# WKV's time mix as two matmuls per projection from scaled weights, in place of VectorE operations, with another order of the work

### Which function is being tuned?

```python
def _shift(x):
    return jnp.concatenate([jnp.zeros_like(x[:1]), x[:-1]], axis=0)
...
xx = _ln(x, ln1_g, ln1_b)
xs = _shift(xx)
k = jnp.einsum('tbc,oc->tbo', xx * time_mix_k + xs * (1 - time_mix_k), Wk)
v = jnp.einsum('tbc,oc->tbo', xx * time_mix_v + xs * (1 - time_mix_v), Wv)
r = jax.nn.sigmoid(jnp.einsum('tbc,oc->tbo', xx * time_mix_r + xs * (1 - time_mix_r), Wr))
wkv = _wkv(-jnp.exp(time_decay), time_first, k, v)
x = x + jnp.einsum('tbc,oc->tbo', r * wkv, Wo)
...
x = x + _L1_attn_ref(xn, ...) + _L1_ffn_ref(xn, ...)
```

### What does the change do?

The mix is linear, so it is moved into the weights. Once, at the end of the fold of the weights, VectorE makes `before_w = W * (1 - mix)` and scales `W` by `mix`, row by row. A projection is then two products that accumulate in the bank: the scaled weights by `xx[1:3]` and `before_w` by `xx[0:2]`. The four VectorE operations of a chunk's `mix` step go, and with them `mixed` and its semaphores; what waited for the third mix now waits for the third projection. `MERGE` is replaced on every engine; the PE string stays 855 steps long, the DVE string goes from 375 to 359. In PE's string, 12 steps of `a` (three chunks of four) stood behind the last `m`; now 16 do (four chunks).

```diff
-            "a": "x1 moments mix wkv0 wkv1", "b": "x2 mix2 vv",
+            "a": "x1 moments wkv0 wkv1", "b": "x2 mix2 vv",
...
 MERGE = {
     "pe":
...
-        "mmmabmbmbffbfabmfbamammmmmmmmbmmfmmfmmbffbfbambmbmabambffafmfmmmmmmbmmmmmmfmbfmfbfabfbababmbbamffmfmmfmmmmm"
-        "bmfbfmmbfmmbfbfbambmbamamaffmfmfmbfffbffbabbbababffaffbfbffbfabfbabababffffbfbffbfbfbabbbaaaffffbfffbffbbb"
+        "mbmmbmbmbmmffmfmmfamamamammfmmfmmmmmmfmfbmfmmmammbmmmabamffmbmmfbfbmmbmmbmbmmmmmmmmfmbfmmbafamabmbammbffb"
+        "ffbmmbmmmmmmfmbffffababababffbffbbfbfffbafababbabffbffbfbfffbafababbabffbffbfbfffbafababbabffbffbfbfbfffbb"
         "bbbffff",
...
-        mixed = sb("mixed", [P, 3, CH])
+
+        before_w = sb("before_w", [P, 3, C])
+        mix_left = sb("mix_left", [P, 3])
...
             def a_zzT(c):
                 act.wait_ge(zzT_psum, at(zzT_psum, c))
-                act.wait_ge(mix, at(mix, c - 1, 3))
+                act.wait_ge(kvr_psum, at(kvr_psum, c - 1, 3))
...
                 act.wait_ge(wkv, at(wkv, c, k_("nd")))
-                act.wait_ge(mix, at(mix, c, 3))
+                act.wait_ge(kvr_psum, at(kvr_psum, c, 3))
...
+                    m = COL["tmk"]
+                    dve.tensor_scalar(mix_left[:, :], colv[:, m:m + 3], -1.0, 1.0, ALU.mult, ALU.add).then_inc(mix_w, 1)
+                    dve.wait_ge(mix_w, 1)
+                    for k, n in enumerate(("wk", "wv", "wr")):
+                        ins = dve.tensor_scalar(before_w[:, k, :], W[n], mix_left[:, k:k + 1], None, ALU.mult)
+                    ins.then_inc(mix_w, 1)
+                    dve.wait_ge(mix_w, 2)
+                    for k, n in enumerate(("wk", "wv", "wr")):
+                        ins = dve.tensor_scalar(W[n], W[n], colv[:, m + k:m + k + 1], None, ALU.mult)
+                    ins.then_inc(mix_w, 1)
...
-            def a_mix(c):
-                dve.wait_ge(xx_ready, at(xx_ready, c))
-                dve.wait_ge(xx_carry, at(xx_carry, c - 1))
-                dve.wait_ge(kvr_psum, at(kvr_psum, c - 1, 3))
-                before = xx[:, 0:2, :].rearrange("p t n -> p (t n)")
-                dif = mixed[:, 2, :]
-                dve.tensor_tensor(dif, xx[:, 1:3, :].rearrange("p t n -> p (t n)"), before, ALU.subtract)\
-                   .then_inc(dif1_done, 1)
-                dve.wait_ge(dif1_done, at(dif1_done, c))
-                for k, n in enumerate(("tmk", "tmv", "tmr")):
-                    dve.scalar_tensor_tensor(mixed[:, k, :], dif, col(n), before, ALU.mult, ALU.add).then_inc(mix, 1)
...
             def a_kvr(c, i):
-                pe.wait_ge(mix, at(mix, c, i + 1))
-                pe.wait_ge(*((xx_ready, at(xx_ready, c)) if i == 0 else (kvr_done, at(kvr_done, c, i))))
-                pe.matmul(AB[:, :], W[("wk", "wv", "wr")[i]], mixed[:, i, :], start=True, stop=True)\
-                  .then_inc(kvr_psum, 1)
+
+                if i == 0:
+                    if c == 0:
+                        pe.wait_ge(mix_w, 3)
+                    pe.wait_ge(xx_ready, at(xx_ready, c))
+                    pe.wait_ge(xx_carry, at(xx_carry, c - 1))
+                else:
+                    pe.wait_ge(kvr_done, at(kvr_done, c, i))
+                pe.matmul(AB[:, :], W[("wk", "wv", "wr")[i]], xx[:, 1:3, :].rearrange("p t n -> p (t n)"),
+                          start=True, stop=False)
+                pe.matmul(AB[:, :], before_w[:, i, :], xx[:, 0:2, :].rearrange("p t n -> p (t n)"),
+                          start=False, stop=True).then_inc(kvr_psum, 1)
```

More of the change, by code:

```diff
@@ L87 @@
     "pe":
[L88 to L92, removed]
@@ L93 @@
-        "pmpmmmbmrpmpmbfmmbfbfbfmbfbmmmammmmffmfafamammmmmmmmmmbmmfffmbfbfbmbmbmmbmbffmfmfmammmamamammfmmffbffmmmbm"
-        "mmmabmbmbffbfabmfbamammmmmmmmbmmfmmfmmbffbfbambmbmabambffafmfmmmmmmbmmmmmmfmbfmfbfabfbababmbamffmfmmfmmmmm"
-        "bmfbfmmbfmmbfbfbambmbamamaffmfmfmbfffbffbabbbababffaffbfbffbfabfbabababffffbfbffbfbfbabbbaaaffffbfffbffbbb"
+        "ppppppppppwpwpwppwwpprwwpppwpppppmmmmpppmpmppmmmmmpmpmmmmppmpmpmmmmpmpmmmmrmpmmpmmmmppmpmpmmmmppmmppmmmmmm"
+        "mpppmpmppmmmmmpmpmmmmppmpmpmmmmppmmpmpmmmmammappamapmfmpmmfmmmmmmbpfpfmfmmammmbppmamarammffmpmpmpmpmmmmffp"
@@ new lines @@
+        "mbpmmmmmbpmpbmmbbbmbmmmmmmfppmpmpffpfpfmbmmmmpmbpmmmbffbfmfmmppbpmpmmmpmpmbbampmpamfafaffmfmpppmmpmmmbmmmm"
+        "mmmmbfffmfmmbmammamamapmbmpmmbmmbmbmbmmmbmmmmmmrbmmpapafamfmmapbpmmpbpmmbmmbfbmpmpmmmbmmmmpbpfmfmmmmppmmpm"
+        "mpfffmfmmpmmpbmmmfmfffmfmmmmmmbpbmmpffbfmbfmmbmmbammamamamfpppmmfpmmmbmmfffmmbpmmapabababffbfmbmbfmmrmmmpb"
+        "mmmmpmmmfmbffffbambammababmmffbffmmbmbmmmmmmmmfbfmmffamfammammammbffbfmmbmfmmbmmbmbmmbmmmmmmfmbfmmmbfffmbm"
+        "mbmmbmbmbmmffmfmmfamamamammfmmfmmmmmmfmfbmfmmmammbmmamabamffmbmmfbfbmmbmmbmbmmmmmmmfmbfffmbafamabmbammbffb"
@@ L96 @@
+        "ffbmmbmmmmmmfmbffffababababffbffbbfbfffbafababbabffbffbfbfffbafabababbffbffbfbfffbafababbabffbffbfbfbfffbb"
         "bbbffff",
     "act":
-        "pppppppppppppprpppppppmpmppmppmmmpmmpmmpmppmpmmmpmmprmpmmmmmmmmmpmpppmmmpmmmppmmpmmppmpmpmmmmpmpmpmppmpamm"
-        "apfmmafpapaamfpmppamfpmmmpamfpmrapmbmmbmfbfbmbabbmfmmmbbbabffmffapappmfpmammmmpbfmbfpmpmmmmpbfppbbpmbbmmmp"
-        "mmpbbpmbbfmmmmpppmpfmampfmmampmpffffapamppfmaapmmfmamffpmmammbmrpmbfpfbmabbmfbbmmbbbmbpffmffaamaamfmmmammf"
@@ L101 @@
[L101 to L105, removed]
+        "pppppppppppppprpppppppmmpmppppmmmpmpmmmpmppmpmmmpmmprmmpmmmpmppmpmmmpmppmmmmpmpppmpmmpmpmmmpmppmpmmmpmppmm"
@@ new lines @@
+        "ammafpapmpfamaapmfmamfmmmpffmfambmpfpmambramaapmapmpffmpammmffpmbmmpmmpbbbbmbbbbmmmfmmpbppfmpffpffmbmpmfpm"
+        "mbmbffbfmbbpmppbbbpmmmpmbafpmpamfafafafpfafppmmpammmmmfmmbmbfffmmabmamfmaamaapmbbmbbambbmbbmprmmmmmbmbfmap"
+        "aafampmfapapbmpmbbambbmbbbfbmpmmmpmmpfmfmpmmpfpmpmffffmmbpfmmbmmfffpfmfmmmfmbpbmbffbfbmbbbmbammfpamafmaaap"
+        "pmfpmafmmmmfffbmbapmafababbabbffbfbbbarmpmfammmpmfmmmbmfbfffafbambbafmabbaabffbfbbmmamfmmfmmmbfbmfmfafamfa"
+        "mfammaabffmfbmabbbmfmbbbmmbmmmfmmbfbmmfmbfffmbbmbbfmbbmbbmmffmfamfamfamamaamfmfmammmfmffmambfbmmamamabaamf"
@@ L106 @@
+        "fbbfmbbabbbmmfbmmmfmmmbfbfmffambafafbbabbmaabbfffbbfammmmfmmbfbfmffafababfabbbaabbffbfbfafbfbffafbafabbfbb"
+        "abbbaabfffaffbfbffafbafabbfabbaabbbbffafffbfbffafbafabbfbbabbbaabffffafbfbfbfffbbbbbfbbbfff",
     "dve":
-        "ppppppwwpwpprpprwrwpwwppwpppppppppprrprpppppppppppaapappfafppaapfapprbrprpbfafffafbffapbfppbfppfpppppfabap"
-        "ffppfappafffapfafabpprbfffpafpbaffafbarfrbafffffbfpafappfappbfffffbfaabapfafappbfaappbfffffafbaafpfbpprfba"
-        "pafffffbfaaffafbafrbrfaffffbffafaaffbfafafbfaabffafbaafbffffafabaffbfaabfffaffafbaffbfaabfffffafbaffafbafa"
@@ L110 @@
-        "fbfffafabaffbfaabfffaffafbaffbfaabfffffafbaffafbffbffffbf",
+        "ppppppwwpwppwwrpprwrwpwpppppppppppprrrpppppppppppppppaappfafafpafabfppffrfpparrapbppppbffbfpfffppffbfpppaa"
+        "ppbffpfapfffaffbfaabpaapprbfbaafrfppabrfapfppbppffffpbfffbppffffffpaapbffafafabfafpffbfaprpabffbfpaafbffff"
+        "afabffbfaafbrfrfffafabffbfbffffffaabfffaafafafbfffbaabffbfaafbffffafabffbfaafbffffafabffbfaabfffffafabffbf"
+        "aabfffffafabffbfaabfffffafabffbfbffffffbf",
     "pool":
-        "pppppsssssssspppppsssssssssssspppgggpgpgagggppapbsssssssssssssssspbpppggggpggaggppgabpgggpbsssssssssssssss"
@@ L113 @@
-        "sappgbggggagggpbgapgggbpggaggbssssssssssssaggggbgagggbgagggbgagggbaggggbgagggbgagggbab",
+        "pppppsssssssspppppsspssssssspssspppggggpgagpggabppssssssssspssspssssbpgpggggapgggpbgagggpbasspsssssssssssp"
+        "ssspbpgggggagpgggbagggpbgagggbassssssssssssbgggggaggggabgggbgagggbaggggbgagggbgagggbab",
     "sp":
-        "ppwwppwwawwwwppwwwwwwwwmppmmmmmmmmmmmmppmmmmmmmmmppmmmmmmmmmmmmmmmmmppmmmmmmmmmmmppmmammmmmppmammmmmmppmmm"
-        "mmmmmmmmfmmmmmmmppmmmmmmmmmmmpmpmmmmmmammmmmpfmpmmmmmmammmmmpmpmmmmmfmmmmmmmammmmmmmmmmfmmmmmmmmmmmpmmmpmm"
@@ L117 @@
-        "mmmfmammmmmmmmmmpmmammmmmfmmmmmmmpammmmmmmmmfmmmmmmmmmammmmfmmmmmmmmammmmmfmmmmmmmammmmmmmmmmmfmmmmmmmammm"
-        "mfmmamfmafafff",
+        "ppwwppwwawwwwwwwwppwwwwmmmppmmmmmmmmmmppmmmmmmmmmmmmppmmmmmmmmppmmmmmmmmmmppmmmmmmmamppmmmmmmmmmmmmammmmmp"
+        "pmmmmmmmmmmmmpmmpmfmmmmmmmmmppmmmmmammpfpmmmmmmmmmmmmammmmmmmmmmmmfmammmmmpmpmmmmmmmmmmmpmmmmmmmfmmmmmmmmm"
+        "mpmapmmmmfmmmmmmmammmmmmmfmmmmmapmmmmmmfmmmmmammmmmmmmmmmmmfmmmmmmmmmmmmammfmmmmmmmmmmammmmmmmmmmmmfmmmmma"
+        "mmmfmamfafafff",
@@ L379, in build @@
         xx_carry = signal("xx_carry")
-        dif1_done = signal("dif1_done")
-        mix = signal("mix_step", 3)
+        mix_w = sem("mix_weights")
         kvr_psum = signal("kvr_psum", 3)
@@ L952, in w_fold @@
                 if e == EXPERTS - 1:
-                    rows = mixed[:, 0, 0:P // 2].bitcast(BF16)
+                    rows = mixed2[:, 0, 2 * P:2 * P + P // 2].bitcast(BF16)
                     three_parts(AB[0:S, P:2 * P], rows[0:S, :], left[:, 2 * P:3 * P], left[:, 3 * P:4 * P], rest)
@@ L1248, in _ @@
```

(2 more changed lines are left out.)

### What did one profiled run look like?

How to read it: one execution, slowest core, us unless ns; L and a number is a source line. 1 busy time by engine, 2 the same in 40 slices (tenths; PEclk the granted TensorE clock), 3 DMA queues, 4 the chain that set the end, 5 groups by cost and what they waited for, 6 DMA issues and landing times.

```text
span 1298.7 us, 18695 instructions
## 1 busy us (share of the span) xinstructions
PE 952.4 (73%) x5819; PEld 787.2 (61%) x5861; DVE 793.8 (61%) x1743; ACT 617.8 (48%) x1166; POOL 425.0 (33%) x596
## 2 busy tenths in 40 slices
PE   3565856778468888886789788887789789456646
PEld 3444746757267776775667767766576676334434
DVE  2262231158437267774187877784877796888795
ACT  1123422446145545653266675644556665455444
POOL 2152152442721351417425323144514311524100
PEclk9677987999789998988789998987999988888689
DMA  7134554664434563543354625534543532100000
GB/s 259 57 95 137 167 172 122 189 183 122 130 97 123 165 201 105 152 149 124 115 155 134 176 80 173 152 111 140 146 130 107 162 93 79 45 20 25 9 9 8
DMA packets 139906, 156.45 MB, mean 120 GB/s; under 512 B 12832, under 2 KB 89120, under 8 KB 139808
## 3 DMA queue, kind: packets, MB, share of 16 engines
q1 hardware_dynamic: 131616, 138.47, 35.5%
q0 software_dynamic: 8192, 16.79, 4.4%
HBM read 120.08 MB, written 35.13 MB: 120 GB/s over the span
## 4 chain that ended last, share of the span: by engine, by line
PE 35%; DVE 20%; issue 19%; ACT 9%; POOL 8%; another core or an unknown queue 7%; DMA 1%; SPq 0%; DVEq 0%; POOLq 0%; ACTq 0%
PE up L1400 6%; PE down L1417 5%; PE mix L1465 3%; PE mix L1450 2%; POOL rs L573 2%; DVE st L935 2%; PE wkv L1429 2%; PE ffn L1503 2%; POOL y_in L635 2%; PE ffn L1494 1%; PE pre L1257 1%; DVE ab L1167 1%; PE pre L1368 1%; DVE x L1113 1%
## 5 line engine op out<-in xcount | busy, mean ns | idle before, releaser
L1400 PE MATMUL up<-xgT,w_s 128*128 128x128 f32 x1344 | 201.5, 298 | 81.0 <-ACT hid L726 38.9
L1400 PEld LDWEIGHTS up<-xgT,w_s 128*128 128x128 f32 x1344 | 184.9, 210 | 102.9 <-issue 84.2
L571 POOL TENSOR_SCALAR rs<-mv 128x4 f32<-128x4 f32 x48 | 15.2, 316 | 593.5 <-DVE mv L939 580.3
L1417 PE MATMUL down<-w_s,hid 128*128 128x128 f32 x1344 | 189.1, 287 | 2.7 <-issue 0.7
L635 POOL DMA_INDIRECT y_in<-expert_out,idx x128 | 135.6, 1060 | 153.3 <-DMA expert_out<-ygs 62.0
L1417 PEld LDWEIGHTS down<-w_s,hid 128*128 128x128 f32 x1344 | 180.8, 204 | 6.6 <-issue 3.7
L726 ACT ACTIVATE hid<-up 128x512 f32<-128x512 f32 x168 | 99.9, 595 | 166.2 <-PE up L1400 113.9
L623 POOL DMA_INDIRECT expert_rows<-xn,idx x128 | 131.6, 1028 | 52.6 <-issue 37.0
L1231 DVE TENSOR_TENSOR hh<-ffn,silu 128x352 f32<-128x352 f32 x64 | 33.3, 520 | 82.2 <-ACT silu L820 43.6
L1450 PE MATMUL mix<-mixed,wck_s 128*128 128x512 f32 x128 | 72.2, 648 | 14.0 <-issue 7.5
L970 DVE TENSOR_TENSOR s_m<-pre,mask_s 128x512 f32<-128x512 f32 x16 | 11.0, 689 | 115.7 <-PE pre L1339 114.5
(11 more groups left out here) (261 smaller groups left out, 2018.0 us busy)
## 6 DMA issues: line engine op xcount, KB each, us to landing
w_s<-w_dram SPq DMA_DIRECT2D x176, 256.0 KB, 3.7
w_s<-up_weights SPq DMA_DIRECT2D x168, 256.0 KB
xgs<-expert_rows SPq DMA_DIRECT2D x42, 256.0 KB
expert_out<-ygs SPq DMA_DIRECT2D x42, 256.0 KB
expert_rows<-relu SPq DMA_DIRECT2D x2, 2560.0 KB, 13.5
xin<-x_dram SPq DMA_DIRECT2D x16, 256.0 KB, 4.6
residual<-r_out SPq DMA_DIRECT2D x16, 256.0 KB
r_in<-residual SPq DMA_DIRECT2D x16, 256.0 KB
```

Of the source, the lines that this page charges most:

```text
L1400: ins = pe.matmul(tile(HB, k), w1_s[:, n % WR, k * P:(k + 1) * P], xgT[:, Q % 2, j, :], start=True, stop=True)
L1417: ins = pe.matmul(tile(YB, j), hid[:, n % 2, k, :], w2_s[:, n % WR, k, :], start=False, stop=(j == NT - 1 and k == FC - 1))
```

### How fast was the old version?

| | before |
|---|---|
| time, median of 3 runs | 1311.51 us (1308.11 to 1319.51) |
| the profiled execution | 1300.52 us, span 1298.7 us, mean granted TensorE clock 0.88 |
| TensorE (PE) busy | 952.4 us, 73% of the span |
| VectorE (DVE) busy | 793.8 us, 61% |
| ScalarE (ACT) busy | 617.8 us, 48% |
| GpSimd (POOL) busy | 425.0 us, 33% |
| chain that ended last, by engine | PE 35%, DVE 20%, issue 19%, ACT 9%, POOL 8% |

### Did it help?

Change in run time: -5.0%.

The kernel after takes 1243.49 us (median of 10 runs, 1239.33 to 1249.06) against 1310.47 us before (10 runs): a ratio of 0.950, 95% interval 0.947 to 0.954, or about 65 us less.

The account below looks back on a forecast made before the run. The prediction took TensorE as fullest while the experts run and VectorE behind them. Its terms, -9 +16 -13, summed to about -6 us on 1310.47 us: likeliest 1305 us, between 1280 and 1332.

Parts of the forecast that it names:

- VectorE's relief in the tail: Behind the experts' last matmul: 2.9 us less VectorE work a chunk gives back some 8 to 10 us over three to four chunks.
- TensorE's products: Before the tail: second products put 38 us on TensorE over about twelve chunks, a third to half showing, 13 to 19 us.
- the order: Up to the last expert step: one more chunk's WKV moved behind it and VectorE feeding TensorE sooner, together 10 to 15 us.
- the fullest engine: While the experts run: TensorE, busy 165 of 200 us against VectorE's 141; behind the experts it was VectorE.
- The tail's own term: In the tail, where scans stand 51.3 us apart: 2.9 us less VectorE work gives back 2 to 3 us a chunk.
- the rival named in the prediction: Up to the experts' end TensorE bounds, nearly all 38 us show; tail gives back 10; near 1335 us; slower by over 1%: 0.27.

### Why was the prediction wrong?

The main cause of the measured 5% is the new order, together with VectorE's mix leaving that order; neither the order nor the new operations gain the 65 us alone. With the old operations the new order took 1274.5 us (0.975 of the time before, 33 us less). In the new order without VectorE's mix and without the second products the kernel took 1238.4 us (0.947, 36 us less again), and the second products bring it to the 1243.5 us of the kernel after (0.950). In the old order the same steps give nothing: without mix and second products it took 0.997 of the time before, and the new operations took 1333.5 us (1.020, 26 us more). The prediction's sum was -9 for VectorE's relief in the tail, +16 for TensorE's products and -13 for the order, about -6 us; the runs put about -36, +5 and -33 us in these places.

**The sum treated the order as a repair.** The prediction credited 10 to 15 us to the new order and to VectorE feeding TensorE sooner, together, as an answer to TensorE's new load. The order alone is worth 33 us with the operations untouched. In the traces it cuts TensorE's idle time from 346 to 313 us (1298.7 less 952.4, and 1271.0 less 957.8). The stretch from the 22nd expert quad to the last goes from 500 to 436 us, with a chunk's WKV work moved behind it, and the tail grows from 195 to 224 us. That one more chunk stands behind the experts was read correctly from the string; that TensorE would also stand idle less ahead of them (91 to 65 us in that stretch), whatever the operations, was not in the sum. Over the whole kernel the wait of the experts' up matmul falls from 81.0 us to 54.4, and the part of it that ends with ScalarE's `hid`, its activation of the up matmul's result, goes from 38.9 to 17.7. Which of the many exchanged steps does this was not tried.

**TensorE's added work was charged to the fullest engine.** The prediction let a third to a half of about 38 us show before the tail, 13 to 19 us. In the new order the 48 second products (49.0 us busy) cost 5 us over the whole kernel, which the noise does not tell from nothing: 1243.5 us with them, 1238.4 us with the product of the predecessor left out (0.950 and 0.947, with overlapping intervals). In the profiled executions the 49.0 us went three ways. The span grew by 1.3 us, TensorE's idle time fell by 22 us, and the rest of its work took 26 us less (967.4 less 49.0, against 944.5), at a granted clock of 0.917 against 0.899. No single wait accounts for the idle time: in front of the projections it fell only from 12.5 to 9.0 us. The clock has two levels, 2.4 and 1.2 GHz, so a clock of 0.98 is nearly all at the upper one. Between the kernel before and the kernel after it moved the same way: in the mixed stretch, where TensorE's idle time fell from 91 to 48 us, it was 0.98 against 0.91, and over the kernel the mean up matmul went from 298 to 286 ns. The Trainium skill, page "TensorE: Matmul & The Clock Gate", section "What's actually happening", says that the slow clock is the default and activity releases it; the trace agrees in direction (0.91 with 91 us idle, 0.98 with 48).

**VectorE's relief was sized for the tail and hardly beyond it.** The prediction gave it 8 to 10 us behind the experts, because VectorE is the fullest engine only there, and ahead of them no more than a share of the 10 to 15 us credited to the order. In the new order the mix cost 36 us (1274.5 us with it, 1238.4 us with neither mix nor second products). A second measurement agrees: with VectorE's old load put back on a scratch tile that nobody reads, beside both products, at 16 places ahead of the scans, the new order took 1282.6 us, 39 us more than the kernel after. Cut at the same quads, the three stretches from 282 us on are longer by 12 us (332 against 320), 14 us (438 against 424) and 17 us (229 against 212): most of the price falls where TensorE is busier. The tail's own term was about right in size: with the real mix in the new order the scans followed each other by 47.0 us, in the kernel after by 44.6, so 2.4 us a chunk, where 2 to 3 was forecast, and the tail took 224 us against 212. With the scratch load TensorE's idle time rose by 26 us (270 to 296) and its busy time by 17 us, with the same products, at a granted clock of 0.902 against 0.917. The likely way there, argued and not traced through: each engine takes its steps in a fixed order, so 2.9 us ahead of a scan move the scan and what TensorE and ScalarE wait for from it. The Trainium skill, page "TensorE: Matmul & The Clock Gate", section "Architectural detail: the array is 16× 32×32, not 1× 128×128", says that VectorE's queue is strictly first in, first out; this run is in line with that, as operations that nobody reads stood in the chain of waits, and the scans stood 49.8 us apart where the kernel after has 44.6.

**The time of the rival named in the prediction came in the old order, and only in part by its mechanism.** It said that TensorE's 38 us could show nearly whole up to the experts' end, the tail give back 10, and the time end near 1335 us. With the new operations in the old order the kernel took 1333.5 us. But against the kernel before, the two stretches up to the last expert quad grew by 24 us (322 to 328 and 500 to 518), and the tail gave nothing back (195 to 198), so the closeness of the two times is partly luck. In the old order the products cost 30 us (1.020 less 0.997 with neither mix nor products), or 20 us where VectorE's load is there too (1.015 against 1), while VectorE's load cost nothing that shows: 0.997 without it against 1 with it, and 1.015 against 1.020 with the products there.

So one operation has a different price in each order: the products 20 to 30 us in the old one and about 5 us, not told from nothing, in the new one, VectorE's mix work about nothing in the old one and 36 to 39 us in the new one. The pattern is that work an order was laid out around is nearly free in it, and work pushed into an order laid out without it costs most of its length. In either order, taking out the load that it held gained about 0.3% (old order without the mix 0.997; new order without the second products 0.947 against 0.950), inside the noise. That this pattern is the rule is argued from four prices, not shown. In particular the 36 and 39 us hold for places chosen by hand.

What stays open is how much of the 65 us needs the new operations. The new order gives 33 us with the old operations and places chosen by hand, so the old order was at least that far from the best for them. An order laid out for the old operations might close more of the remaining 31 us; it was not tried.

### What carries over to other kernels?

In this kernel, where every engine runs a fixed order, an operation had no price of its own. So measure it in the order that will be shipped, and do not judge an exchange of work by its price in an order made for the work that goes. Take out a load altogether to find whether it is paid for: here removing 47 us from VectorE in the old order, and 49 us from TensorE in the new one, each gained about 0.3%. Busy shares did not name the engine whose work counted. What helped was to change one engine's load and see whether its idle time took it in or the span grew.

### What did the runs show that was not expected?

TensorE was the busiest engine in every one of these kernels (73 to 78% of the span), yet in the new order 49 us more of matmuls lengthened the profiled span by 1.3 us (1236.4 to 1237.7), while VectorE, 61% busy, passed 43 us of 47 on to it (1237.7 to 1280.7). The Trainium skill, page "Perfetto Trace Analysis", section "Identifying the Most-Contended Engine", takes the engine of the highest occupancy as the one to optimise first, and for TensorE asks for other measures than its matmul busy share. By busy share over the span, and in the two stretches where 26 of the 43 us arose, VectorE was behind TensorE; here the measurement decides.
